# A graph attention and recurrent stack on eight cores: the attention mask of two groups added by TensorE in the bank, and two recurrent transposes moved to DMA

**Trace summary.** The page is one execution under the profiler, slowest core; times in us unless marked ns, Lnnn a source line. Parts: engine busy times, 40 slices in busy tenths (PEclk is TensorE's granted clock), DMA queues, the critical chain, the costliest instruction groups (busy, mean ns, idle before and its releaser), DMA issues.

```text
span 242.2 us, 5541 instructions; the slowest of 8 cores (239.1 to 242.2 us)
## 1 busy us (share of the span) xinstructions
...
## 2 busy tenths in 40 slices
...
DMA packets 23536, 10.03 MB, mean 41 GB/s; under 512 B 13393, under 2 KB 22865, under 8 KB 23506
## 3 DMA queue, kind: packets, MB, share of 16 engines
...
## 4 chain that ended last, share of the span: by engine, by line
PE 42%; ACT 22%; DVE 10%; DMA 8%; issue 7%; POOL 7%; SPq 2%; DVEq 0%; ACTq 0%; POOLq 0%
ACT prob L927 11%; PE banks L522 7%; PE banks L523 7%; PE banks L524 7%; PE banks L658 5%; DMA nat<-hs_lo 5%; DMA fc_sb<-in_fc 3%; POOL hs_lo L1204 3%; PE banks L647 2%; PE banks L772 2%; ACT prob L919 2%; SPq L511 2%; ACT probT L935 1%; POOL ln_rstd_t L1103 1%; DVE hn L1288 1%
## 5 line engine op out<-in xcount | busy, mean ns | idle before, releaser
L927 ACT ACTIVATE prob<-prob,negmax 128x128 f32<-128x128 f32 x128 | 49.4, 393 | 0.1
L1204 POOL TENSOR_TENSOR hs_lo<-hs,hs_hi 128x512 f16<-128x512 f32 x18 | 21.0, 1174 | 36.7 <-DVE hs_hi L1541 18.2
L1155 POOL TENSOR_TENSOR prob<-prob,rowinv 128x512 f32<-128x512 f32 x32 | 33.9, 1074 | 12.0 <-DVE rowinv L1374 11.9
L658 PE MATMUL banks<-u_t,probT 128*128 128x128 f32 x256 | 31.3, 276 | 0.0
L658 PEld LDWEIGHTS banks<-u_t,probT 128*128 128x128 f32 x256 | 30.1, 192 | 1.0 <-ACT probT L935 0.3
L1350 DVE CUSTOM_DVE_ANT_0 logit<-banks,l_mask_t 128x128 f32<-128x128 f32 x128 | 28.2, 284 | 0.8 <-ACT prob L927 0.6
L927 ACT ACTIVATION_READ_ACCUMULATOR prob<-prob,negmax 128x1 f32 x128 | 24.7, 193 | 0.0
L522 PE MATMUL banks<-hs_hi,whh_hi 128*128 128x512 f16 (+1 forms) x63 | 23.2, 369 | 0.2 <-POOL hs_lo L1204 0.2
L523 PE MATMUL banks<-agg_lo_t,wih_hi 128*128 128x512 f16 (+1 forms) x63 | 23.2, 369 | 0.0
L524 PE MATMUL banks<-hs_hi,whh_lo 128*128 128x512 f16 (+1 forms) x63 | 23.2, 369 | 0.0
L522 PE MATMUL banks<-agg_hi_t,wih_hi 128*128 128x512 f16 (+1 forms) x63 | 23.2, 369 | 0.0
...
## 6 DMA issues: line engine op xcount, KB each, us to landing
...
```

Of the source, the lines that this page charges most:

```text
L658: last = mm(bank_of(st)[:, 0:D], probT[:, b % RPT, cols(h)], u_t[:, b % RU, cols(h)], start=(h == 0), stop=(h == HEADS - 1))
L927: a.activation(prob[:, b % RP, cols(h)], prob[:, b % RP, cols(h)], ACT.Exp, scale=sign, bias=negmax[:, b % RP, h:h + 1], accum_out=rowsum[ ...
L1155: p.tensor_tensor(four(prob[:, b % RP, c]), four(prob[:, b % RP, c]), rowinv[:, b % RP, 4 * half:4 * half + 4].unsqueeze(2) .broadcast_to( ...
L1204: p.tensor_tensor(hs_lo[:, g, :], hs[:, g, :], hs_hi[:, g, :], ALU.subtract)\
```

**Old kernel.**

- time, median of 3 runs: 245.18 us (243.68 to 245.51)
- profiled execution, its own time: 243.99 us
- span of its slowest core: 242.2 us (all cores 239.1 to 242.2)
- busy, share of the span: TensorE 94%, VectorE 84%, ScalarE 79%, GpSimd 62%
- DMA: 10.03 MB, mean 41 GB/s
- chain that ended last: TensorE 42%, ScalarE 22%, VectorE 10%, DMA 8%, issue 7%, GpSimd 7%

**Task.**

```python
def block0(feats, adj_mat):                       # 8 heads
    feat_proj = (feats @ fc_w + fc_b).reshape(bs, n, HEADS, dim).transpose(0, 2, 1, 3)
    q = feat_proj @ q_w + q_b
    k = feat_proj @ k_w + k_b
    logits = q + jnp.swapaxes(k, -1, -2)
    masked = logits + (1.0 - adj_mat[:, None]) * NEG      # NEG = -1e9
    masked = leaky_relu(masked, negative_slope=0.01)
    attn = softmax(masked, axis=-1)
    ...
    return sigmoid(attn @ feat_proj @ fp_w + fp_b + feats)

def block3(x, A):                                 # 5 layers
    h = x
    for l in range(5):
        m = h @ weight[l]
        agg = jnp.einsum('bij,bid->bjd', A, m)
        h = gru_cell(agg, h, w_ih, w_hh, b_ih, b_hh)
    return h

x = x + block0(relu(layernorm(x)), adj)
x = x + block1(...)    # attention with one head
x = x + block2(...)    # aggregation and two dense layers
x = x + block3(relu(layernorm(x)), adj)
```

**Patch.** For graphs 0 to 7 (groups 0 and 1) the mask is an f16 tile that holds (adj - 1) times 30000, and a new constant, ident_veto, is the identity times 30000. TensorE adds the product of the two into the logits' banks ahead of the logits (two more products of 512 columns for a graph). ScalarE's leaky step then reads the banks and writes prob, and one VectorE reduction, MX, takes the negated maximum over each head in place of the eight masked minima and SM. Graphs 8 to 15 keep the old way. The transposes of recurrent steps 16 and 17 go by DMA. All order lists are new. On VectorE the leaky steps of graphs 1, 4 and 7 are gone (now ScalarE's) and it takes one division half, NM:2,0; ScalarE has 5 halves of U instead of 10 and 13 halves of PT instead of 16. The order lists are cut here but for SyncE's.

```diff
--- before.py
+++ after.py
@@ -42,9 +42,12 @@
 GRU_GROUPS = (0, 0, 1, 0, 1, 2, 3, 0, 2, 3, 1, 2, 3, 0, 2, 3, 1, 2, 3, 1)
 GRU_STEPS = [(GRU_GROUPS[:s].count(g), g) for s, g in enumerate(GRU_GROUPS)]
 GRU_AT = {layer_group: s for s, layer_group in enumerate(GRU_STEPS)}
-MOVED = (1, 3, 4, 7, 8, 9, 10, 11, 12, 13, 14, 15)
+MOVED = (1, 3, 4, 7, 8, 9, 10, 11, 12, 13, 14, 15, 16, 17)
 KEPT = [s for s, (layer, _) in enumerate(GRU_STEPS) if layer > 0 and s not in MOVED]
 SIGMOID_FROM = 6
+VETO = 30000.0
+VETO_GROUPS = (0, 1,)
+MASKED = [b for b in range(B) if b // GB not in VETO_GROUPS]
 FINISHED = [g for layer, g in GRU_STEPS if layer == LAYERS - 1]
 
 
@@ -110,64 +113,64 @@
...
     "sync": """
-        T:1 T:3 T:4 T:7 T:8 T:9 T:10 T:11 T:12 T:13 T:14 T:15
+        T:1 T:3 T:4 T:7 T:8 T:9 T:10 T:11 T:12 T:13 T:14 T:15 T:16 T:17
     """,
...
@@ -235,6 +238,7 @@
         b2_sb = sb("b2_sb", [128, D])[:, :]
         eps_sb = weight(AT_EPS, 1)
         ident16 = sb("ident16", [128, 128], f16)
+        ident_veto = sb("ident_veto", [128, 128], f16)
         zeros = sb("zeros", [128, W4], f16)
         G_hi = sb("G_hi", [128, HEADS * D], f16)
         G_lo = sb("G_lo", [128, HEADS * D], f16)
@@ -311,6 +315,7 @@
         h0_biased = signal("h0_biased")
         x_half = signal("x_half")
         s_ready, s_masked = signal("s_ready"), signal("s_masked")
+        s_topped, veto_set = signal("s_topped"), signal("veto_set")
         s_leaky, s_negmax = shared("s_leaky", "LK"), signal("s_negmax")
         exps, row_inv, prob_normed = signal("exps"), signal("row_inv"), shared("prob_normed", "NM")
         probT_ready, probT_kept = signal("probT_ready"), shared("probT_kept", "PT")
@@ -356,6 +361,7 @@
         xw = sb("xw", [128, S, W4])
         adj_in = sb("adj_in", [128, S, W4])
         l0_mask = sb("l0_mask_t", [128, 2, W4])
+        l0_veto = l0_mask[:, :, :].bitcast(f16)
         l1_mask = sb("l1_mask_t", [128, S, W4], mybir.dt.bfloat16)
         adj_self = sb("adj_self_t", [128, S, W4])
         edges = sb("edges_t", [128, S, W4], f16)
@@ -434,7 +440,7 @@
             "PW": lambda l: [(wih_lo_ready, l)],
             "HT": lambda n, g: [(hT_lo[n], g)],
             "KQ": lambda g: [(kq_lo, 2 * g + 1)],
-            "S": lambda b: [(s_masked, b)] * 2,
+            "S": lambda b: [(s_masked, MASKED.index(b)) if b in MASKED else (s_leaky, b)] * 2,
             "U": lambda b: [(u_kept, b, 0), (u_kept, b, 1)],
             "PT": lambda b: [(probT_kept, b, 0), (probT_kept, b, 1)],
             "O": lambda b: [(y_ready, b)],
@@ -619,12 +625,19 @@
                         g, j = divmod(b, GB)
                         pe.wait_ge(*kq_lo.at(2 * g + 1))
                         pe.wait_ge(*const_set.at(g % 2))
+                        if b not in MASKED:
+                            pe.wait_ge(*l0_mask_ready.at(g))
+                            pe.wait_ge(*veto_set.at(0))
                         for half in range(2):
                             pe.wait_ge(*k_block.at(g, half))
                             for free in bank_free(st, half):
                                 pe.wait_ge(*free)
+                            if b not in MASKED:
+                                mm(bank_of(st, half)[:, :], ident_veto[:, :],
+                                   l0_veto[:, g % 2, cols(j)].unsqueeze(1).broadcast_to([128, 4, N]),
+                                   start=True, stop=False)
                             mm(bank_of(st, half)[:, :], q_rows[:, g % 2, cols(j)], k_rows[:, g % 2, 4 * half:4 * half + 4, :],
-                               start=True, stop=True).then_inc(s_ready.sem, 1)
+                               start=b in MASKED, stop=True).then_inc(s_ready.sem, 1)
                     elif kind == "U":
                         b = st[1]
                         g, j = divmod(b, GB)
@@ -822,6 +835,7 @@
                         a.activation(q_places(fcb_q), fcb_sb.unsqueeze(1).broadcast_to([128, 2, HEADS]), ACT.Copy)\
                             .then_inc(fcb_placed.sem, 1)
                         a.activation(ident16[:, :], ident, ACT.Copy).then_inc(fcb_placed.sem, 1)
+                        a.activation(ident_veto[:, :], ident, ACT.Copy, scale=VETO).then_inc(veto_set.sem, 1)
                     elif kind == "PK":
 
                         act.wait_ge(*first_loaded.at(0))
@@ -913,14 +927,21 @@
                     elif kind == "LK":
 
                         b = st[1]
-                        act.wait_ge(*s_masked.at(b))
+                        if b in MASKED:
+                            act.wait_ge(*s_masked.at(MASKED.index(b)))
+                        else:
+                            act.wait_ge(*s_ready.at(2 * b + 1))
                         if b >= RP:
                             act.wait_ge(*probT_ready.at(2 * (b - RP) + 1))
-                        a.activation(prob[:, b % RP, :], logit[:, b % RT, :], ACT.Prelu, scale=-1.0, alpha=0.01)\
+                        source, scale = (logit[:, b % RT, :], -1.0) if b in MASKED else (two_banks(("S", b)), 1.0)
+                        a.activation(prob[:, b % RP, :], source, ACT.Prelu, scale=scale, alpha=0.01)\
                             .then_inc(s_leaky.sem("scalar"), 1)
                     elif kind == "E":
                         b = st[1]
-                        act.wait_ge(*s_negmax.at(b))
+                        if b in MASKED:
+                            act.wait_ge(*s_negmax.at(MASKED.index(b)))
+                        else:
+                            act.wait_ge(*s_topped.at(b))
                         act.wait_ge(*s_leaky.at(b))
                         sign = 1.0 if ("LK", b) in scalar_order else -1.0
                         for h in range(HEADS):
@@ -1123,9 +1144,12 @@
                         g = st[1]
                         pool.wait_ge(*adj_loaded[g].at(0))
                         if kind == "AM":
-                            if g >= 2:
-                                pool.wait_ge(*s_masked.at(GB * (g - 2) + GB - 1))
-                            p.tensor_scalar(l0_mask[:, g % 2, :], adj_in[:, g, :], 1.0, 1e9, ALU.subtract, ALU.mult)\
+                            if g - 2 in VETO_GROUPS:
+                                pool.wait_ge(*s_ready.at(2 * (GB * (g - 2) + GB - 1) + 1))
+                            elif g >= 2:
+                                pool.wait_ge(*s_masked.at(MASKED.index(GB * (g - 2) + GB - 1)))
+                            tile, low = (l0_veto[:, g % 2, 0:W4], VETO) if g in VETO_GROUPS else (l0_mask[:, g % 2, :], 1e9)
+                            p.tensor_scalar(tile, adj_in[:, g, :], 1.0, low, ALU.subtract, ALU.mult)\
                                 .then_inc(l0_mask_ready.sem("gpsimd"), 1)
                         else:
                             p.tensor_scalar(l1_mask[:, g, :], adj_in[:, g, :], 0.0, -9e15, ALU.is_le, ALU.mult)\
@@ -1323,9 +1347,12 @@
                     elif kind == "AM":
                         g = st[1]
                         dve.wait_ge(*adj_loaded[g].at(0))
-                        if g >= 2:
-                            dve.wait_ge(*s_masked.at(GB * (g - 2) + GB - 1))
-                        v.tensor_scalar(l0_mask[:, g % 2, :], adj_in[:, g, :], 1.0, 1e9, ALU.subtract, ALU.mult)\
+                        if g - 2 in VETO_GROUPS:
+                            dve.wait_ge(*s_ready.at(2 * (GB * (g - 2) + GB - 1) + 1))
+                        elif g >= 2:
+                            dve.wait_ge(*s_masked.at(MASKED.index(GB * (g - 2) + GB - 1)))
+                        tile, low = (l0_veto[:, g % 2, 0:W4], VETO) if g in VETO_GROUPS else (l0_mask[:, g % 2, :], 1e9)
+                        v.tensor_scalar(tile, adj_in[:, g, :], 1.0, low, ALU.subtract, ALU.mult)\
                             .then_inc(l0_mask_ready.sem("vector"), 1)
                     elif kind == "AL":
                         g = st[1]
@@ -1355,12 +1382,19 @@
 
                         b = st[1]
                         m = negmax[:, b % RP, :]
-                        dve.wait_ge(*s_masked.at(b))
+                        dve.wait_ge(*s_masked.at(MASKED.index(b)))
                         v.scalar_tensor_tensor(m, m, 0.01, m, ALU.mult, ALU.min).then_inc(s_negmax.sem, 1)
+                    elif kind == "MX":
+                        b = st[1]
+                        dve.wait_ge(*s_leaky.at(b))
+                        if b >= RP:
+                            dve.wait_ge(*exps.at(HEADS * (b - RP) + HEADS - 1))
+                        v.tensor_reduce(negmax[:, b % RP, :], prob[:, b % RP, :].rearrange("p (h j) -> p h j", h=HEADS),
+                                        AX.X, ALU.max, negate=True).then_inc(s_topped.sem, 1)
                     elif kind == "LK":
                         b = st[1]
                         t = logit[:, b % RT, :]
-                        dve.wait_ge(*s_masked.at(b))
+                        dve.wait_ge(*s_masked.at(MASKED.index(b)))
                         if b >= RP:
```

(42 more changed lines are left out.)

23 lines of the change are left out of this document (16 added, 7 removed).

**Outcome.** The kernel now needs 0.79% more time.

The changed kernel takes 247.66 us (median of 20 runs, 244.58 to 249.39) against 245.17 us for the kernel before in the same comparison (20 runs, 243.63 to 246.36). The ratio is 1.0079, 95% interval [1.0053, 1.0106]: slower by 0.8%, where 0.8% less had been forecast.

The account below looks back on a forecast made before the run. The prediction took ScalarE to bound the stretch the mask touches. About 1.1 us of relief there, 0.5 us before the first exponential and 0.5 us from the DMA transposes made about 2 us: 243.2 us, range 240.3 to 246.3 us.

Parts of the forecast that it names:

- ScalarE's own work for the pace: From 40 us on: ScalarE, busy 19.93 of 20 us, sets the pace, though VectorE is nearly as full.
- VectorE's freed time: Graphs 0 to 7: the 20 us left over on VectorE are spent only where they unload ScalarE.
- The sum of ScalarE's work: ScalarE in the mask's stretch: 4.7 us moved off, 3.2 and 0.4 us taken on, relieved of about 1.1 us.
- the maxima: VectorE, eight graphs: eight maxima over 1024 columns, 1.0 to 1.3 us each, about 9 us.
- A mis-sized term: VectorE, eight graphs: loses 29 us, with masked minima at 2.9 us a graph, and gains about 9 us.
- The shorter way into the first exponential: Ahead of the first exponential: a shorter way, perhaps 0.5 us gained.
- the two transposes by DMA: Late stretch: 2 x 0.45 us off TensorE, 2 x 1.01 off ScalarE, but slower transfers; 0.5 us gained.
- The forecast's way to a slower kernel: Eight graphs: ScalarE waits 0.3 us each, TensorE's 3.5 us unhidden, about 247.5 us; slower by over 1% given 0.17.
- TensorE's 3.5 us of mask products: TensorE, eight graphs: 16 added products of 512 columns, 0.22 us each, 3.5 us, mostly falling into its slack.

**Why the kernel became slower where a gain was forecast.**

**The main cause** is one instruction that the forecast left out. The new lists give one half of graph 2's division to VectorE. It reads two operands from SBUF, and it starts while GpSimd runs instructions that read and write SBUF too. It took 3.85 to 3.88 us on every core, ended 0.55 us after the third instruction that GpSimd had begun behind it, and held TensorE for 1.3 us and ScalarE, which set the pace, for 2.1 us. With only this half given back to GpSimd the kernel took 244.77 us, ratio 0.9989 [0.9958, 1.0021], against 1.0079 [1.0053, 1.0106] as changed (each to the kernel before on the same chip). The part of the span between the first and the last exponential of the attention went from 93.2 us (at full clock) to 90.7. With the division left on VectorE and GpSimd's neighbouring work moved away, the same instruction took 1.19 us and the pause was gone, in two different orders, and it ended some 0.55 us after GpSimd's instruction there too: so its length comes from what GpSimd does beside it, not from the operation. The first of these orders took 249.92 us, as GpSimd's 5 us of moved work then held TensorE for 4.1 us later; the second took 245.79 us, ratio 1.0047 [1.0021, 1.0073]. The Trainium skill, page "SBUF — State Buffer", section "Who interferes with whom", says that VectorE and GpSimd share a pair of ports as an exclusive lock, and that a VectorE instruction with two SBUF inputs contends with a GpSimd instruction that reads SBUF. The trace agrees, with 3.9 us beside a run of GpSimd instructions and 1.19 us beside one.

**Which step failed.** The forecast took ScalarE's own work for the pace and said that VectorE's freed time is spent only where it unloads ScalarE; a wait of ScalarE for VectorE it put at nothing. That step failed: ScalarE waited 2.06 us for TensorE, which had waited for VectorE's division and for the step behind it. The sum of ScalarE's work came out near the forecast. On core 3 its leaky steps take 2.9 us more (3.2 forecast), its copies of U and PT 4.8 us less (4.7) and the second identity 0.3 us (0.4), so 1.6 us less in all where 1.1 had been forecast; the maxima took 1.21 us each (1.0 to 1.3). Its whole busy time fell by no more than 1.3 us (191.3 to 190.0 on the slowest cores), though the two late copies, 2.0 us, are gone as well: the new lists also give it two more casts of the state, 1.2 us. But a sum of busy time holds only while the pacing engine never waits. The steps moved from GpSimd to VectorE were not looked at, though the division stood in the change's list and GpSimd's work around it was in the new order.

**A mis-sized term.** VectorE was said to lose 29 us of work and to gain 9. Its busy time did not fall at all: 203.1 us before, 204.2 after. The 284 and 82 ns of a masked minimum overlap; in the kernel before they start 0.21 us apart, as here on VectorE of core 1:

```profile
43.24 0.28 DVE L1350 CUSTOM_DVE_ANT_0 logit<-banks,l_mask_t 128x128 f32<-128x128 f32 x1
43.45 0.08 DVE L1350 DVE_READ_ACCUMULATOR2_ANT negmax<- 128x1 f32 x1
43.45 0.28 DVE L1350 CUSTOM_DVE_ANT_0 logit<-banks,l_mask_t 128x128 f32<-128x128 f32 x1
```

Eight of them cost 1.7 us a graph and not 2.9. So what left VectorE is 8 x (1.7 + 0.25) + 3.9 = 19.5 us; the maxima (9.7), the copies taken over (about 5.1, eight halves of 0.64) and the division (3.9) fill 18.7 of it again. The 1.9 us between this account and the busy times were not followed.

**The shorter way into the first exponential** was counted as 0.5 us gained; it became 0.5 to 0.75 us lost (first exponential at 23.2 us before, 23.95 after, 23.7 with the division given back; medians of eight cores). The new list of ScalarE puts three leaky steps ahead of the first exponential, the old one a single one; what each of them costs there was not tested. ScalarE and VectorE of core 3 after the change:

```profile
20.13 1.02 ACT L937 ACTIVATE prob<-banks 128x1024 f32<-128x1024 f32 x1 [0.20 <-PE banks L639]
...
21.53 2.07 ACT L937 ACTIVATE prob<-banks 128x1024 f32<-128x1024 f32 x2
23.50 0.39 ACT L948 ACTIVATE prob<-prob,negmax 128x128 f32<-128x128 f32 x1
```

```profile
22.05 1.21 DVE L1392 TENSOR_REDUCE negmax<-prob 128x8 f32<-128x1024 f32 x1
```

In the kernel before the first exponential of this core began at 22.49 us.

**What held.** With the division given back, the attention from its first to its last exponential takes 2.2 us less than before (90.7 against 92.9), where 1.1 had been forecast. The part behind them took 0.6 us less (0.5 forecast, for the two transposes by DMA), but that figure shows little: the same part, with the same lists, took medians of 124.5 to 126.2 us in five variants, against 125.3 in the kernel before. With the two late transposes put back on TensorE the kernel became slower, 1.0143 [1.0113, 1.0173], so moving them did not cost.

**Why even that version only equals the kernel before.** Most of its cores are faster, the slowest is not. Over all runs with the division given back (11, against 21 of the kernel before) the median core takes 239.85 us against 241.2, but the median of the slowest cores is 242.9 us against 243.0, and the mean granted clock is 0.990 against 0.996. In the profiled execution the clock falls on two cores at 12 to 16 us and on one at 184 to 190 us, where the kernel before keeps 1.00 everywhere until its last 4 us. The last of these is the slowest core (242.3 us). There TensorE had waited 2.35 us for a transposed state that took 5.33 us to land; in the kernel before that wait is 1.1 to 1.6 us. On five cores of the changed kernel products of 512 columns start 0.43 us apart instead of 0.22 behind the pause at 43 us, and on none where that pause is gone or filled with products of zeros. The Trainium skill, page "TensorE: Matmul & The Clock Gate", section "What's actually happening", says that the clock depends on how busy TensorE has been, and these rows are in line with that. What the clock costs the slowest core was not isolated: with the clock kept at the start by earlier warm-up products the kernel took 245.43 us, ratio 1.0026 [0.9997, 1.0055], and those products delay the first exponential by 0.6 us. How much of the attention's 2.2 us is the mask in the banks, and how much the order of the lists, also stays open; the mask was not run alone.

**The rival paths.** The forecast's way to a slower kernel was that the maximum between two ScalarE steps makes ScalarE wait 0.3 us in each of eight graphs, with TensorE's 3.5 us of mask products unhidden, 247.5 us in all. (Added to the 243.2 us of the forecast these terms give 249.1, not 247.5.) The measured 247.66 us is near that figure by luck, as it came by another way: ScalarE's idle time before the leaky steps is one pause of 2 us at graph 5, not a small one in each graph, and the mask products are in the version with the division given back too, whose attention is 2.2 us shorter than before.
